# A selective scan with a ternary product: decays made four slots sooner, output norm statistics on ScalarE

## What was changed

The decays of each stream are made four slots sooner: the first stream of a chunk in slots 8 to 11 of the chunk before, the second in slots 12 to 15, the third and fourth in slots 0 to 7. Each stream has a semaphore of its own in place of a common one. The second norm's statistics, a bn_stats of VectorE over two tiles of 256 columns for each half, are replaced by ScalarE's work: each tile is copied from PSUM to SBUF with a running sum, the sum becomes the negative mean, and a second pass squares the difference with another running sum. The last pass of the norm reads the copy in SBUF, and TensorE may use the PSUM bank again as soon as the copies are made. The tail of the last chunk keeps VectorE's statistics.

```diff
@@ -63,7 +63,7 @@
 SLOT = {0: (0, 0), 2: (0, 1), 4: (0, 2), 6: (0, 3), 5: (1, 0), 7: (1, 1), 9: (1, 2), 11: (1, 3),
         8: (2, 0), 10: (2, 1), 12: (2, 2), 14: (2, 3), 13: (3, 0), 15: (3, 1), 1: (3, 2), 3: (3, 3)}
 LATE = (1, 3)
-STATS = {5: (0, 0), 9: (0, 1), 12: (1, 0), 15: (1, 1)}
+STATS = {5: (0, 0), 9: (0, 1)}
 MEAN, SQUARES = slice(1, 6, 3), slice(2, 6, 3)
 LAST_SLOT = [6, 11, 14, UPC + 3]
 END = (slice(0, QT), slice(QT, QT + 1), slice(QT + 1, LT))
@@ -194,12 +197,18 @@
             proj_ps b_ps rest_b z_ps u_ps rest_ps x_ps xnt_ps ffn_ps
             proj_ok b1_ok b2_ok b3_ok
             abs_z exp_z w_z ln_z rp_ok v_ok dtt_ok ut_ok u1_ok u2_ok u3_ok aarg_ok afirst_ok
-            decay_ok decay0_ok scan_ok past_ok first_ok carry_ok dbx_ok prod_ok y_ok y_sum0 y_sum1
-            stats_ok lnv_ok rstd_ok shift_ok xn_ok xnt_ok out_ok
+            decay0_ok scan_ok past_ok first_ok carry_ok dbx_ok prod_ok y_ok y_sum0 y_sum1
+            stats_ok lnv_ok rstd_ok shift_ok xn_ok xnt_ok out_ok copied mean_ok squares_ok
             end_prod end_bn end_st end_ln end_rs end_xn end_tr end_xnt end_ffn end_out""".split()
         S = {n: sem(n) for n in names}
         c_in = [[sem(f"c_in{a}{b}") for b in range(NLS)] for a in range(NG)]
         xt_in = [sem("xt_in0"), sem("xt_in1")]
+        decay_ok = [sem(f"decay_ok{g}") for g in range(STREAMS)]
+
+        def decays_made(c, g):
+
+            return c.times(G, 0 if g == 0 else G)
+
         y_sum = [S["y_sum0"], S["y_sum1"]]
         u_first = [[sem(f"u_first{q}{part}") for part in range(PARTS)] for q in range(2)]
         u_out, u_in = [sem("u_out0"), sem("u_out1")], [sem("u_in0"), sem("u_in1")]
@@ -482,7 +491,7 @@
                     n = g // H * G + j
                     nc.scalar.activation(decay[g][:, :, j, 1:LS],
                                          dtt[c.par][:, h, :].rearrange("p (s l) -> p s l", l=LS)[:, :, 1:LS],
-                                         ACT.Exp, scale=a_neg[:, h, n:n + 1]).then_inc(S["decay_ok"], 1)
+                                         ACT.Exp, scale=a_neg[:, h, n:n + 1]).then_inc(decay_ok[g], 1)
 
             def tiles(q):
                 return misc[q][:, :].rearrange("p (t d) -> p t d", t=QT)
@@ -607,12 +616,36 @@
             def rstd_of(c, k, q):
 
                 m, ts = 2 * k + q, slice(q * QT, (q + 1) * QT)
-                act.wait_ge(S["stats_ok"], c.times(4, m + 1))
+                if k == 0:
+                    act.wait_ge(S["stats_ok"], c.times(2, m + 1))
+                    spread = stats[:, q, SQUARES]
+                else:
+                    act.wait_ge(S["squares_ok"], c.times(LT, (q + 1) * QT))
+                    spread = squares[:, ts]
                 if c.off or k:
                     act.wait_ge(S["shift_ok"], c.times(4, m - 1))
-                nc.scalar.activation(rstd[:, ts], stats[:, q, SQUARES], ACT.Ln, bias=eps_col[:], scale=1.0 / D).then_inc(S["lnv_ok"], 1)
+                nc.scalar.activation(rstd[:, ts], spread, ACT.Ln, bias=eps_col[:], scale=1.0 / D).then_inc(S["lnv_ok"], 1)
                 act.wait_ge(S["lnv_ok"], c.times(4, m + 1))
                 nc.scalar.activation(rstd[:, ts], rstd[:, ts], ACT.Exp, scale=-0.5).then_inc(S["rstd_ok"], 1)
+
+            def out_stats(c, q):
+
+                ts = slice(q * QT, (q + 1) * QT)
+                act.wait_ge(S["ffn_ps"], c.times(LT, (q + 1) * QT))
+                act.wait_ge(S["v_ok"], preps(c) * 2)
+                if c.off:
+                    act.wait_ge(S["shift_ok"], c.times(4, q - 1))
+                for t in range(QT):
+                    tt = q * QT + t
+                    nc.scalar.activation(xs[c.par][:, tt, :], misc[q][:, t * D:(t + 1) * D], ACT.Identity,
+                                         accum_out=sums[:, tt:tt + 1]).then_inc(S["copied"], 1)
+                act.wait_ge(S["copied"], c.times(LT, (q + 1) * QT))
+                nc.scalar.activation(neg_mean[:, ts], sums[:, ts], ACT.Copy, scale=-1.0 / D).then_inc(S["mean_ok"], 1)
+                act.wait_ge(S["mean_ok"], c.times(2, q + 1))
+                for t in range(QT):
+                    tt = q * QT + t
+                    nc.scalar.activation(w_t[:, t, :], xs[c.par][:, tt, :], ACT.Square, bias=neg_mean[:, tt:tt + 1],
+                                         accum_out=squares[:, tt:tt + 1]).then_inc(S["squares_ok"], 1)
 
             def normalise(c, q):
                 act.wait_ge(S["shift_ok"], c.times(4, q + 1))
@@ -624,7 +657,7 @@
                 act.wait_ge(S["shift_ok"], c.times(4, 2 + q + 1))
                 for t in range(QT):
                     tt = q * QT + t
-                    nc.scalar.activation(xs[c.par][:, tt, :], misc[q][:, t * D:(t + 1) * D], ACT.Identity,
+                    nc.scalar.activation(xs[c.par][:, tt, :], xs[c.par][:, tt, :], ACT.Identity,
                                          bias=shift[:, tt:tt + 1], scale=rstd[:, tt:tt + 1]).then_inc(S["out_ok"], 1)
 
             def xn_transposed(c, q):
@@ -656,12 +689,15 @@
                     rstd_of(c, 0, 1)
                 if (s, place) == (10, 1):
                     normalise(c, 1)
+                if (s, place) == (12, 0):
+                    out_stats(c, 0)
+                    rstd_of(c, 1, 0)
                 if (s, place) == (12, 1):
                     xn_transposed(c, 1)
-                    rstd_of(c, 1, 0)
                 if (s, place) == (13, 1):
                     normalise_out(c, 0)
-                if (s, place) == (15, 1):
+                if (s, place) == (15, 0):
+                    out_stats(c, 1)
                     rstd_of(c, 1, 1)
                 if (s, place) == (16, 1):
                     normalise_out(c, 1)
@@ -675,10 +711,12 @@
                     for early in range(2):
                         if (i + (1 + early)).exists():
                             prep(i + (1 + early), s - early * UPC, place)
-                    if place == 0 and s < 12 and i.exists():
+                    if place == 0 and i.off == 0 and s < 12:
                         decays(i, 1 + s // 4, k)
-                    if place == 0 and s >= 12 and (i + 1).exists():
-                        decays(i + 1, 0, k)
+                    if place == 0 and i.off and s < 8 and i.exists():
+                        decays(i, 2 + s // 4, k)
+                    if place == 0 and s >= 8 and (i + 1).exists():
+                        decays(i + 1, s // 4 - 2, k)
 
 
             nc.scalar.add_instruction(mybir.InstLoadActFuncSet(
@@ -778,7 +816,7 @@
                     if c.off == 0 and g == 0:
                         dve.wait_ge(S["decay0_ok"], (1 + ls // QT) * G)
                     else:
-                        dve.wait_ge(S["decay_ok"], c.times(STREAMS * G, g * G))
+                        dve.wait_ge(decay_ok[g], decays_made(c, g))
                     if has_past(c, ls):
                         dve.wait_ge(S["first_ok"], ADDED[n + 1])
                     else:
@@ -811,7 +849,10 @@
                 dve.wait_ge(S["ln_z"], c.times(2, q + 1))
                 dve.wait_ge(S["v_ok"], c.times(2, q + 1))
                 if q == 0 and c.off >= 2:
-                    dve.wait_ge(S["decay_ok"], c.times(STREAMS * G, -STREAMS * G - G))
+                    dve.wait_ge(S["decay0_ok"], NLS // QT * G)
+                    for g in range(STREAMS):
+                        if g or c.off > 2:
+                            dve.wait_ge(decay_ok[g], decays_made(c + -2, g))
                     dve.wait_ge(S["aarg_ok"], c.times(2, -2))
                 nc.vector.tensor_tensor(dtt[c.par][:, :, q * QL:(q + 1) * QL], half(q), e_t[:], ALU.add).then_inc(S["dtt_ok"], 1)
 
@@ -838,17 +879,12 @@
 
             def pair_stats(c, k, q):
 
-                m = 2 * k + q
-                if c.off or k:
-                    dve.wait_ge(S["shift_ok"], c.times(4, m - 1))
-                    dve.wait_ge(S["lnv_ok"], c.times(4, m - 1))
-                if k == 0:
-                    dve.wait_ge(y_sum[0], c.times(1, 1))
-                    dve.wait_ge(y_sum[1], c.times(2, 1 + q))
-                    rows = xs[c.par][:, q * QT:(q + 1) * QT, :]
-                else:
-                    dve.wait_ge(S["ffn_ps"], c.times(LT, (q + 1) * QT))
-                    rows = misc[q][:, :].rearrange("p (t d) -> p t d", t=QT)
+                if c.off:
+                    dve.wait_ge(S["shift_ok"], c.times(4, q - 3))
+                    dve.wait_ge(S["lnv_ok"], c.times(4, q - 3))
+                dve.wait_ge(y_sum[0], c.times(1, 1))
+                dve.wait_ge(y_sum[1], c.times(2, 1 + q))
+                rows = xs[c.par][:, q * QT:(q + 1) * QT, :]
                 nc.vector.bn_stats(stats[:, q, :], rows.rearrange("p t d -> p d t")).then_inc(S["stats_ok"], 1)
 
             def shift_of(c, k, q):
@@ -860,8 +896,11 @@
                     else:
                         dve.wait_ge(S["out_ok"], c.times(LT, (q + 1) * QT - LT))
                 ts = slice(q * QT, (q + 1) * QT)
```

(16 more changed lines are left out.)

## What the kernel has to compute

```python
def attn(x, x_proj_w, x_proj_b, dt_proj_w, dt_proj_b, A_log):     # x: (4, 2048, 256)
    proj = x @ x_proj_w.T + x_proj_b                              # 64 + 16 + 16 columns
    dt_r, Bm, C = jnp.split(proj, [64, 80], axis=-1)
    dt = softplus(dt_r @ dt_proj_w.T + dt_proj_b)
    A = -jnp.exp(A_log)                                           # (256, 16)
    dA = jnp.exp(jnp.einsum('bld,dn->bldn', dt, A))
    dBX = (dt * x)[..., None] * Bm[:, :, None, :]
    # a scan over the 2048 steps: s[l] = dA[l] * s[l-1] + dBX[l], for each of 256 x 16
    ...
    return jnp.einsum('bldn,bln->bld', dBX, C)

def ffn(input, weight, alpha, bias):
    return jnp.einsum('bsd,od->bso', input, ternary_quantize(weight) * alpha) + bias

x = layernorm(x + attn(x, ...))
x = layernorm(x + ffn(x, ...))
```

## Where the time went without the edit

| | |
|---|---|
| median of 3 runs | 799.57 us (796.08 to 800.95) |
| the profiled execution | 797.21 us, span 795.5 us |
| VectorE (DVE) busy | 737.4 us, 93% |
| TensorE (PE) busy | 689.8 us, 87% |
| GpSimd (POOL) busy | 680.7 us, 86% |
| ScalarE (ACT) busy | 592.6 us, 74% |
| chain that ended last | POOL 75%, issue 20% |

### Its profile

How to read it: one execution, slowest core, us unless ns; L and a number is a source line. 1 busy time by engine, 2 the same in 40 slices (tenths; PEclk the granted TensorE clock), 3 DMA queues, 4 the chain that set the end, 5 groups by cost and what they waited for, 6 DMA issues and landing times.

```text
span 795.5 us, 19511 instructions
## 1 busy us (share of the span) xinstructions
PE 689.8 (87%) x7206; PEld 606.7 (76%) x7206; DVE 737.4 (93%) x801; ACT 592.6 (74%) x1179; POOL 680.7 (86%) x573
## 2 busy tenths in 40 slices
PE   4478899798998979899897989989798998979896
PEld 3267878687887878788787878878688887868784
DVE  5569999999999999999999999999999999999996
ACT  4776688778778877877877787787778778777633
POOL 2249989898989989898998989999898989989992
PEclk8679999999999999999999999999999999999999
DMA  4868586584867658596774768676494856747301
GB/s 110 190 189 209 161 195 197 145 217 131 219 179 169 221 148 201 147 218 178 163 227 122 189 184 203 194 172 208 116 251 135 213 185 166 207 126 215 111 14 40
DMA packets 190034, 136.46 MB, mean 172 GB/s; under 512 B 84914, under 2 KB 169716, under 8 KB 189940
## 3 DMA queue, kind: packets, MB, share of 16 engines
q1 hardware_dynamic: 188978, 134.42, 63.8%
q10 hardware_dynamic: 962, 0.80, 0.4%
HBM read 111.59 MB, written 23.59 MB: 170 GB/s over the span
## 4 chain that ended last, share of the span: by engine, by line
POOL 75%; issue 20%; PE 1%; DVE 1%; DMA 1%; POOLq 1%; ACT 0%; SPq 0%; DVEq 0%; ACTq 0%
POOL states L450 65%; POOL past L418 7%; POOL a_first L433 2%; POOL carry L423 1%; DMA w_proj<-in_xproj_t 1%; PE misc L1201 0%; PE misc L1243 0%; POOLq L417 0%; PE y L1047 0%; DMA out_y<-xs 0%; DVE xs L970 0%; POOLq L449 0%; DVE end_stats L960 0%; ACT xs L605 0%; ACT xs L627 0%
## 5 line engine op out<-in xcount | busy, mean ns | idle before, releaser
L450 POOL TENSOR_TENSOR states<-states,c_all 128x1024 f32<-128x1024 f32 x255 | 602.8, 2365 | 20.6 <-DVE states L788 1.8
L788 DVE TENSOR_TENSOR_SCAN states<-decay,dbx 128x1024 f32<-128x1024 f32 x256 | 583.4, 2280 | 22.4 <-ACT decay L483 9.1
L483 ACT ACTIVATE decay<-dtt,a_neg 128x508 f32<-128x508 f32 x504 | 327.6, 712 | 0.0
L1015 PE MATMUL dbx<-b_diag,u_stack 128*128 128x64 bf16 x4096 | 273.7, 247 | 22.8 <-DVE states L788 15.6
L1015 PEld LDWEIGHTS dbx<-b_diag,u_stack 128*128 128x128 bf16 x4096 | 247.9, 122 | 41.4 <-DVE states L788 22.4
L1047 PE MATMUL y<-ident,states 128*128 128x128 f32 x2048 | 270.8, 276 | 7.8 <-ACT xs L605 4.2
L1047 PEld LDWEIGHTS y<-ident,states 128*128 128x128 f32 x2048 | 235.5, 143 | 35.1 <-issue 14.6
L418 POOL TENSOR_TENSOR past<-a_first,states 128x8 f32<-128x8 f32 x192 | 53.4, 278 | 57.9 <-DVE states L788 56.5
L1159 PE MATMUL misc<-w_ffn,e_t 128*128 128x256 f32 x240 | 67.9, 405 | 0.0
L524 ACT ACTIVATE u_parts<-misc 128x512 bf16<-128x512 f32 x32 | 19.1, 596 | 50.4 <-PE misc L1094 50.4
L613 ACT ACTIVATE rstd<-stats,eps_col 128x2 f32<-128x2 f32 x60 | 17.5, 292 | 50.5 <-DVE stats L852 50.5
(11 more groups left out here) (107 smaller groups left out, 569.1 us busy)
## 6 DMA issues: line engine op xcount, KB each, us to landing
c_all<-c_scr SPq DMA_DIRECT2D x128, 512.0 KB, 5.0
u_stack<-u_scr SPq DMA_DIRECT2D x256, 128.0 KB, 3.6
u_scr<-u_parts SPq DMA_DIRECT2D x30, 384.0 KB, 4.4
out_y<-xs SPq DMA_DIRECT2D x31, 256.0 KB, 3.4
xt<-in_x_t SPq DMA_DIRECT2D x14, 512.0 KB, 5.7
b_diag<-b_scr SPq DMA_DIRECT2D x240, 8.0 KB
b_scr<-b_parts SPq DMA_DIRECT2D x16, 128.0 KB, 2.0
u_scr<-u_parts SPq DMA_DIRECT2D x6, 128.0 KB, 2.4
```

The lines of the kernel that those rows point to most:

```text
L450: nc.gpsimd.tensor_tensor(h[:], h[:], c_all[:, g // H, ls], ALU.mult).then_inc(S["prod_ok"], 1)
L483: nc.scalar.activation(decay[g][:, :, j, 1:LS], dtt[c.par][:, h, :].rearrange("p (s l) -> p s l", l=LS)[:, :, 1:LS], ACT.Exp, scale=a_neg[ ...
L788: nc.vector.tensor_tensor_scan(out=states[r][:].rearrange("p g l -> p (g l)"), data0=decay[g][:, ls].rearrange("p g l -> p (g l)"), data1= ...
L1015: last = nc.tensor.matmul(dbx[r][:, b, :, k * BL:(k + 1) * BL].rearrange("p g l -> p l g"), u_stack[c.par][:, blk, h * P:(h + 1) * P], b_d ...
```

## Measured

The kernel now needs 1.8% more time.

With the change the kernel takes 813.14 us (812.58 to 813.97) against 798.58 us before, the median of four runs: a ratio of 1.0183, 95% interval 1.0159 to 1.0207. It is slower by 14.6 us. The profiled execution has a span of 810.9 us; VectorE is busy for 742.6 us (737.4 before), ScalarE for 652.9 us (592.6), GpSimd for 681.4 us (680.7).

The account below looks back on a forecast made before the run. VectorE was taken to pace the loop, busy 44.71 of 46.55 us a chunk. Plus 2.8 us stall, minus 0.7 decay wait, minus some catching up gave about 1.6 us a chunk, or 24 us: 824 us, range 794 to 842.

Parts of the forecast that it names:

- one mechanism: Slot 12: statistics precede ScalarE's copy of the transposed rows; TensorE waits, holding y sums and the next dbx fill; scan late.
- the stall: Behind slot 12's late copy, ending near 449.8, the scan of 450.45 was to start about 2.8 us late.
- a misread row: ScalarE was taken to finish slot 11's decays at 444.33; 3.2 us statistics, 0.45 root and 1.25 decays were added.
- ScalarE's load in a chunk: Two copies and two squares a half, about 3.2 us with the mean operation, raise ScalarE from 36.83 to some 43 us.
- the forecast's own sum: Per chunk: plus 2.8 us, minus 0.7 for the decay wait, minus some catching up; about 1.6 us, or 24 us.
- the decay wait: VectorE's scan waiting for its decay, 8.5 us over 600 us, was to go: 0.66 us a chunk.
- the other side: If ScalarE reaches slot 12 some 3 us sooner, TensorE never stalls: 1.4 us a chunk saved, 778 us; faster given 0.18.
- The statistics' part: Two output statistics of 0.69 us a chunk leave VectorE; this saving was held to be earned outside the delaying chain.
- the second half would pass ScalarE's lateness to the next chunk's projection: In slot 15 the second half's statistics wait for their ffn product and delay the next chunk's projection; no size given.

## Review

### Why the prediction was right on the direction and too high on the size

**The main cause.** The change made the kernel 14.6 us slower, 1.0183 times (1.0159 to 1.0207), because the output norm's statistics, moved from VectorE to ScalarE, made three other things late, while the time that they freed on VectorE was worth nothing. First, ScalarE's copy of the transposed rows stands behind the statistics, and TensorE waits 0.85 us for it in each chunk (512 rows, 16 slots of the loop with one scan of VectorE in each). Second, VectorE's shift (negative mean times reciprocal root) came up just behind the start of GpSimd's product, and in three chunks it took 2.25 us. Third, ScalarE comes late to the next chunk's projection: in three chunks of the change itself, in nearly every chunk once the copy of the transposed rows stands first. The other half of the change, the earlier decays, is a gain: alone it took 792.5 us, 0.9921 of before (0.9894 to 0.9949). Against that the moved statistics cost 20.6 us. Two repairs give back 16.4 of them: with the copy of the transposed rows made ahead of the statistics the kernel took 802.7 us, with a shift that has one SBUF input (it copies the negative mean and leaves out the product) 803.3 us, with both 796.7 us. Shortening ScalarE's squares to 8 columns on top of both gave 790.7 us.

**What was forecast.** 824 us, from one mechanism: the block of statistics stands ahead of ScalarE's copy of the transposed rows, TensorE waits for the copy with its in-order fills behind it, and the scan comes late. The direction and this mechanism held. The trace after has the wait, 0.85 us in each chunk, where before there was none, and the order, with the same work, is worth 10.4 us.

**The term that was mis-sized.** The forecast put the stall at 2.8 us a chunk; it is 0.85 us. Counted from the scan of slot 8, the copy was to end 17.9 us later and ended 16.0 us later. Some 0.8 us of the difference is a misread row: a run of four decays was taken to end slot 11, but its last two, 1.27 us, were those of slot 12, and the sum then added slot 12's decays again; about 0.5 us of this was made up by slots 8 and 10, which grew. About 1.0 us is price: the copy with a running sum takes 375 ns and the square 502 ns, where both were priced at 561 ns, from a pass that reads two scalars in each partition. So ScalarE's load in a chunk rose to 40.8 us and not to 43. A run of equal instructions in a row of the timeline has to be counted against the program's order before a start is taken from its end.

**The step that was missing.** The forecast took VectorE's shift, two elements in each partition, for nothing. It reads two tensors from SBUF, and so does the u product. Before, the shifts took 173 ns on average; after, the second norm's took 716 ns, up to 2.26 us, and a long one ends with GpSimd's product, which had begun just before it (416.95 to 419.31 against 417.08 to 419.33). With one input from SBUF in the same place, again 0.13 us behind the product's start, it took 0.15 us (156 ns on average), and the kernel 9.8 us less. Nearly all of these 9.8 us lie in three chunks of the fifteen: there slot 0 took about 4.97 us and with the one-input shift 2.94 us, and in two of them slot 2 was long behind it. The shorter waits cost nothing: what slot 13 lost with them, slot 14 gained. The Trainium skill, SBUF — State Buffer, section "Who interferes with whom", states this: "A DVE instruction with two SBUF inputs contends with a GpSimd instruction that reads SBUF", and by the same section the order in which they issue decides which of the two blocks. The runs agree, with 716 ns for two inputs and 156 ns for one, and with the starts told under "VectorE's saving".

**Luck in the size.** With 0.85 us in place of 2.8 the forecast's own sum, less 0.7 us for the decay wait, comes to about 0.15 us a chunk, some 2 us in all. What brought the time nearer to the forecast's 24 us was the shift, which the sum did not hold. With the one-input shift the change took 1.0058 of before (1.0041 to 1.0075): the direction stands without it, at under a third of the size.

**VectorE's saving.** The forecast allowed 1.9 us a chunk for it if nothing else counted (its terms, two times 0.69 and 0.66, make 2.0), and named 778 us, 1.4 us a chunk, as the other side; its own sum gave the statistics nothing, and that held. The decays' 0.6 us in slot 7 came as read from the waits (2.98 to 2.39 us), but 0.45 us went back in slots 8 and 10, where the u product and a shift now met GpSimd's product. The statistics' part did not come at all. With the decays sooner and the statistics cut to 8 columns on VectorE, and nothing added elsewhere, the kernel took 799.6 us, 7 us more than with full statistics: they had spaced the shift away from GpSimd's product. In slot 0 of three chunks, the same three as in the change, the shift began 0.03 to 0.05 us ahead of the product with full statistics and took 0.16 us; with the short ones it began 0.13 us behind and took 2.24 us. With both repairs and short squares a chunk took 46.20 us against 46.22 for the decays alone. A busy share of over 90% on VectorE was read as the pace; behind slot 12 it was not. When the one-input shift freed 0.48 us in slot 13, slot 14 grew by the same 0.48 us, waiting for TensorE, whose ffn slots are about 3.0 us from one fill to the next (507.70 to 510.74 in the trace after).

**Lateness handed on.** The forecast said that the second half would pass ScalarE's lateness to the next chunk's projection, and gave it no price. In the change itself TensorE waited for ScalarE's copy of the projection only in three chunks from 100 to 700 us, 4.7 us in all; none of it was left with the one-input shift. With the copy of the transposed rows ahead and the one-input shift it waited in each chunk, up to 0.2 us, and slot 2 took 3.53 us; with shorter squares this wait was gone and slot 2 took 3.10 us, 6.0 us in all. Before, this half held one idle wait of ScalarE of up to 2.6 us; the statistics fill it and run over.

**What stays open.** How much of the statistics' freed time would be kept if all of VectorE's operations with two SBUF inputs were out of GpSimd's way was not tried; the best run without full statistics on either engine, 790.7 us, is within 2 us of the decays alone. Order and shift act in different places: the slots 12 to 15 of a chunk take 11.45 us in the change, 11.45 us with the one-input shift, and 10.5 us with the copy first, with or without it. In slots 0 to 2 the order, the shift and the lateness overlap (10.4 and 9.8 us alone, 16.4 together), so no exact split is given.

### What to carry to other kernels

Before work is taken from the busiest engine, look at which wait ends last behind that place: here the freed 0.48 us of one slot turned into a wait for TensorE in the next, to the hundredth. Work put ahead in an in-order queue delays what stands behind it, so put first what another engine waits for; the same statistics behind the copy in place of ahead of it were worth 10.4 us. And on VectorE count the small operations with two SBUF inputs beside a busy GpSimd not by their size but by GpSimd's longest instruction, and give them one input where that can be done. Whether they start just before that instruction or just after it can decide: here less than 0.2 us in the start made 2 us in the length.

### What the runs showed of the hardware that was not expected

A VectorE operation on two elements in each partition took 2.25 us, as long as what was left of GpSimd's product of 128 x 1024, both as a tensor_tensor and as a scalar_tensor_tensor (2.24 us); a reduce with one input, also begun 0.13 us behind the product, took 0.15 us. The same scalar_tensor_tensor took 0.16 us where it began 0.03 us ahead of the product, and 2.24 us where it began 0.13 us behind. Removing work from an engine at 93% busy made the kernel slower by 7 us (792.5 to 799.6 us; 0.9921 and 0.9998 of before), as three such operations came up behind the product and no longer ahead of it.
